# Splats and first channel mixing: another order of small operations, and one scaling moved from ScalarE to VectorE

**Profile.** The page is one execution under the profiler, slowest core; times in us unless marked ns, Lnnn a source line. Parts: engine busy times, 40 slices in busy tenths (PEclk is TensorE's granted clock), DMA queues, the critical chain, the costliest instruction groups (busy, mean ns, idle before and its releaser), DMA issues.

```text
span 99.4 us, 1969 instructions; the slowest of 8 cores (98.5 to 99.4 us)
## 1 busy us (share of the span) xinstructions
PE 91.0 (92%) x693; PEld 85.0 (86%) x693; DVE 73.1 (74%) x258; ACT 65.3 (66%) x142; POOL 8.9 (9%) x23
## 2 busy tenths in 40 slices
PE   5989999999999999999989999999999979798670
PEld 5857989999999998879969999999999958777460
DVE  5437578765599699867865986777999886865761
ACT  5167757745755582687358976887777558966850
POOL 1000000019000000048500000000000000210000
PEclk9999999999999999999999999999999999999999
DMA  2999999993000000000000000290000000000001
GB/s 59 130 268 310 320 313 314 363 333 127 0 10 0 0 0 0 0 7 0 0 0 0 0 3 3 64 297 15 0 0 0 7 0 0 0 0 0 0 0 56
DMA packets 2473, 7.45 MB, mean 75 GB/s; under 512 B 280, under 2 KB 800, under 8 KB 2336
## 3 DMA queue, kind: packets, MB, share of 16 engines
q1 hardware_dynamic: 2464, 7.33, 24.2%
HBM read 7.19 MB, written 0.14 MB: 74 GB/s over the span
## 4 chain that ended last, share of the span: by engine, by line
PE 78%; DVE 8%; DMA 7%; issue 2%; ACT 2%; SPq 2%; DVEq 0%
PE y L1066 15%; PE z L1000 8%; PE z L1001 8%; PE z L1002 8%; DMA w_raw<-w 7%; PE y L987 5%; PE y L1002 2%; PE y L1001 2%; PE y L1000 2%; PE z L1008 2%; PE y L1161 2%; PE z L1096 1%; DVE xh L551 1%; PE z L1231 1%; DVE stat L538 1%
## 5 line engine op out<-in xcount | busy, mean ns | idle before, releaser
L413 ACT ACTIVATE hidden<-z,early_params 128x256 f32<-128x256 f32 x72 | 30.0, 471 | 14.4 <-PE z L1002 13.1
L1000 PE MATMUL z<-xT_hi,w_hi 128*128 128x256 f32 x64 | 19.3, 301 | 0.1
L1001 PE MATMUL z<-xT_lo,w_hi 128*128 128x256 f32 x64 | 18.0, 281 | 0.0
L1002 PE MATMUL z<-xT_hi,w_lo 128*128 128x256 f32 x64 | 17.9, 280 | 0.0
L1066 PE MATMUL y<-w_raw,hidden 128*128 128x128 f32 x136 | 16.5, 275 | 0.0
L1066 PEld LDWEIGHTS y<-w_raw,hidden 128*128 128x128 f32 x136 | 15.9, 192 | 0.1
L1000 PEld LDWEIGHTS z<-xT_hi,w_hi 128*128 128x128 f32 x64 | 12.1, 189 | 0.5 <-issue 0.5
L1001 PEld LDWEIGHTS z<-xT_lo,w_hi 128*128 128x128 f32 x64 | 12.1, 189 | 0.1
L1002 PEld LDWEIGHTS z<-xT_hi,w_lo 128*128 128x128 f32 x64 | 12.1, 188 | 0.0
L739 DVE TENSOR_TENSOR h_lo<-hidden,h_hi 128x512 fp32r<-128x512 f32 x14 | 9.6, 689 | 2.1 <-ACT h_hi L441 1.8
L987 PE MATMUL y<-w_hi 128*128 128x256 f32 x54 | 7.8, 292 | 0.0
(11 more groups left out here) (257 smaller groups left out, 187.3 us busy)
## 6 DMA issues: line engine op xcount, KB each, us to landing
w_raw<-w SPq DMA_DIRECT2D x8, 512.0 KB, 10.6
side_params<-side SPq DMA_DIRECT2D x1, 1221.0 KB, 15.0
w_raw<-w SPq DMA_DIRECT2D x2, 256.0 KB, 5.2
w_bc<-w_rows SPq DMA_DIRECT2D x1, 512.0 KB, 5.1
w_bc<-w_rows SPq DMA_DIRECT2D x1, 384.0 KB, 5.6
early_params<-early SPq DMA_DIRECT2D x1, 171.0 KB, 2.7
x_res<-x SPq DMA_DIRECT2D x1, 128.0 KB, 2.7
out<-x_res SPq DMA_DIRECT2D x2, 64.0 KB, 1.6
```

What stands on the lines that cost most here:

```text
L413: last = act.activation(h_of(q, i + n2), z[j % Z_BANKS][:, n2 * TOK:(n2 + 1) * TOK], ACT.Silu, bias=bias1(q, i + n2))
L1000: pe.matmul(dst, hi, m_hi, start=start, stop=False)
L1001: pe.matmul(dst, hi, m_lo, start=False, stop=False)
L1002: return pe.matmul(dst, lo, m_hi, start=False, stop=stop)
```

**Old kernel.**

| | us |
|---|---|
| time before, median of 3 executions (101.83 to 101.97) | 101.87 |
| profiled execution, its own time | 101.15 |
| its span, slowest core (cores 98.5 to 99.4) | 99.4 |
| TensorE matmuls busy | 91.0 (92%) |
| VectorE busy | 73.1 (74%) |
| ScalarE busy | 65.3 (66%) |
| GpSimd busy | 8.9 (9%) |

**Reference program.**

```python
def channel_mixing(x, W_r, W_k, W_v, mu_r, mu_k):       # x is layer-normed, [tokens, 128]
    x_prev = shift_by_one_token(x)
    xr = mu_r * x + (1.0 - mu_r) * x_prev
    xk = mu_k * x + (1.0 - mu_k) * x_prev
    r = sigmoid(xr @ W_r.T)
    return r * (square(relu(xk @ W_k.T)) @ W_v.T)

def splats(x, p, log_scales, amp, Wv, Wo):              # x is layer-normed; 64 splats p
    d2 = maximum(sum(x * x) + sum(p * p) - 2.0 * x @ p.T, 0.0)
    gauss = amp * exp(-0.5 * d2 / exp(log_scales) ** 2)  # [tokens, 64]
    attn = gauss @ gauss.T
    attn = attn / (sum(attn, -1) + EPS)
    return (attn @ (x @ Wv)) @ Wo
```

**Modification.** For the first channel mixing (`o` = 0) VectorE instead of ScalarE scales tile 0 by `mu_r`, between its two copies into `xT_pad`; ScalarE scales the other three tiles, with a semaphore of its own. In the splats TensorE takes the norms of tile 1 ahead of the distance of tile 0, the values of tile 0 ahead of the distance of tile 1, and tile 0's and tile 1's parts of the sum ahead of the second turn of `l_Et`. VectorE takes minimum and value copy tile by tile.

```diff
--- before.py
+++ after.py
@@ -39,6 +39,9 @@
 W_BC_PARTS = ((0, E // 2), (E // 2, E - 1))
 
 SPLIT_BUFS = 3
+
+
+MU_BY_DVE = (0, 0)
 
 
 PLAIN_FIRST = (0, 1)
@@ -259,7 +262,7 @@
             sem(n) for n in ("a_relu_made", "a_negabs", "a_exp", "a_ln", "a_side", "a_delta", "a_decay", "a_drive", "a_scan"))
         a_Dx, a_skip_made, a_hC_made, a_out_mm = sem("a_Dx"), sem("a_skip_made"), sem("a_hC_made"), sem("a_out_mm")
 
-        r_mu_made, r_mixed_made = sem("r_mu_made"), sem("r_mixed_made")
+        r_mu_dve, r_mu_act, r_mixed_made = sem("r_mu_dve"), sem("r_mu_act"), sem("r_mixed_made")
         r_xT, r_k_mm, r_r_mm, r_relu_made, r_sq_made, r_gate_made, r_v_mm, r_sum = (
             sem(n) for n in ("r_xT", "r_k_mm", "r_r_mm", "r_relu_made", "r_sq_made", "r_gate_made", "r_v_mm", "r_sum"))
 
@@ -472,9 +475,11 @@
             def channel_mixing(o):
 
                 for t in range(TILES):
+                    if (o, t) == MU_BY_DVE:
+                        continue
                     act.wait_ge(r_xT, TILES * o + t + 1)
                     act.activation(tile(r_mu, t), xT_pad[:, t * P + 1:(t + 1) * P + 1], ACT.Copy, scale=sp_("mu_r"))\
-                        .then_inc(r_mu_made, 1)
+                        .then_inc(r_mu_act, 1)
                 for t in range(TILES):
                     act.wait_ge(r_k_mm, TILES * o + t + 1)
                     act.activation(tile(r_relu, t), r_k[t][:, 0:P], ACT.Relu).then_inc(r_relu_made, 1)
@@ -901,8 +906,15 @@
                 for t in range(TILES):
                     dve.wait_ge(ln_T, TILES * LN_R[o] + t + 1)
                     dve.tensor_copy(xT_pad[:, t * P + 1:(t + 1) * P + 1], xh_T[t][:, 0:P]).then_inc(r_xT, 1)
-                for t in range(TILES):
-                    dve.wait_ge(r_mu_made, TILES * o + t + 1)
+                    if (o, t) == MU_BY_DVE:
+                        dve.wait_ge(r_xT, TILES * o + t + 1)
+                        dve.tensor_scalar(tile(r_mu, t), xT_pad[:, t * P + 1:(t + 1) * P + 1], sp_("mu_r"), None, ALU.mult)\
+                            .then_inc(r_mu_dve, 1)
+                for t in range(TILES):
+                    if (o, t) == MU_BY_DVE:
+                        dve.wait_ge(r_mu_dve, 1)
+                    else:
+                        dve.wait_ge(r_mu_act, TILES * o + t)
                     dve.scalar_tensor_tensor(tile(r_mixed, t), xT_pad[:, t * P:(t + 1) * P], one_minus[:, 1:2],
                                              tile(r_mu, t), ALU.mult, ALU.add).then_inc(r_mixed_made, 1)
                 for t in range(TILES):
@@ -925,12 +937,12 @@
                     dve.wait_ge(ln_T, TILES * LN_L + t + 1)
                     dve.tensor_copy(tile(l_xT, t), xh_T_dve[t][:, 0:P]).then_inc(l_xT_made, 1)
 
-                for t, b in enumerate(l_dist):
+                for t in range(TILES):
                     dve.wait_ge(l_dt_mm, t + 1)
-                    dve.tensor_scalar(l_dt[:, t * S:(t + 1) * S], b[:, 0:S], 0.0, None, ALU.min).then_inc(l_dt_made, 1)
-                for t, b in enumerate(l_val):
+                    dve.tensor_scalar(l_dt[:, t * S:(t + 1) * S], l_dist[t][:, 0:S], 0.0, None, ALU.min)\
+                        .then_inc(l_dt_made, 1)
                     dve.wait_ge(l_v_mm, t + 1)
-                    dve.tensor_copy(l_v[:, t, 0:P], b[:, 0:P]).then_inc(l_v_made, 1)
+                    dve.tensor_copy(l_v[:, t, 0:P], l_val[t][:, 0:P]).then_inc(l_v_made, 1)
                 dve.wait_ge(l_B_mm, 1)
                 dve.tensor_copy(l_B[0:S, :], l_sum[0:S, 0:P + 1]).then_inc(l_B_made, 1)
                 for t in range(TILES):
@@ -1269,23 +1281,28 @@
                     pe.matmul(l_val[t][:, 0:P], tile(l_xT, t), l_moving[:, S:S + P], start=True, stop=True)\
                         .then_inc(l_v_mm, 1)
 
+                def E_turned(t):
+                    pe.wait_ge(l_Et_made, t + 1)
+                    pe.transpose(l_ET[t][0:S, 0:P], l_Et[:, t * S:(t + 1) * S], ident).then_inc(l_E_mm, 1)
+
+                def splat_sum(t):
+                    pe.wait_ge(l_Et_made, t + 1)
+                    pe.wait_ge(l_v_made, t + 1)
+                    return pe.matmul(l_sum[0:S, 0:P + 1], l_Et[:, t * S:(t + 1) * S], l_v[:, t, :], start=t == 0,
+                                     stop=t == TILES - 1)
+
                 turned(0)
                 norms(0)
                 turned(1)
+                norms(1)
                 distance(0)
-                norms(1)
+                values(0)
                 distance(1)
-                values(0)
                 values(1)
-
-                for t in range(TILES):
-                    pe.wait_ge(l_Et_made, t + 1)
-                    pe.transpose(l_ET[t][0:S, 0:P], l_Et[:, t * S:(t + 1) * S], ident).then_inc(l_E_mm, 1)
-                for t in range(TILES):
-                    pe.wait_ge(l_v_made, t + 1)
-                    last = pe.matmul(l_sum[0:S, 0:P + 1], l_Et[:, t * S:(t + 1) * S], l_v[:, t, :], start=t == 0,
-                                     stop=t == TILES - 1)
-                last.then_inc(l_B_mm, 1)
+                E_turned(0)
+                splat_sum(0)
+                splat_sum(1).then_inc(l_B_mm, 1)
+                E_turned(1)
                 pe.wait_ge(l_B_made, 1)
                 for t in range(TILES):
                     pe.wait_ge(l_E_made, t + 1)
```

**Estimate beforehand.** It took two short stages near the end as bound by a chain of small operations passed between TensorE, VectorE and ScalarE, with no engine full. 101.87 - 0.16 (splats) - 0.01 (channel mixing) = 101.70 us, between 101.42 and 101.98.

**Effect.** Change in run time: -0.5%.

| | before | after |
|---|---|---|
| time, median of 21 executions each | 101.83 us | 101.29 us |
| ratio, 95% interval | | 0.995 (0.9928 to 0.9972) |
| profiled execution, its own time | 101.15 | 100.92 |
| its span, slowest core | 99.4 | 99.1 |
| start of the first mixing's first normed tile to start of VectorE's last operation, range over the 8 cores | 16.18 to 16.19 | 15.50 to 15.53 |

A forecast was written before the change was run, and what follows sets the result against it.

The forecast's parts named there:

- the sum itself: Whole kernel: 101.87 us less 0.16 in the splats and 0.01 in the channel mixing, giving 101.70 us.
- The channel mixing, 0.01 predicted: First channel mixing: VectorE scaling tile 0 instead of ScalarE gains 0 to 0.05 us, 0.01 at the likeliest.
- VectorE's scaling of tile 0 would push the second copy by up to 0.1: First channel mixing: the scaling, about 0.3 long, fills an idle 0.22 between VectorE's copies, moving the second by up to 0.1.
- ScalarE's second scaling would therefore start hardly earlier: First channel mixing: without tile 0, ScalarE's scaling of tile 1 starts hardly earlier, since the second copy is late.
- The splats, 0.16 predicted: Splats: the sum that VectorE copies out comes at about 89.72 instead of 89.88, 0.16 us gained.
- only tile 1's passes left behind its value copy: Splats, sum: tile 0's two passes run ahead; only tile 1's two stay behind the copy of tile 1's values.
- TensorE's work up to the first turn stays the same: Splats: tile 1's norms cost distance 0 about 0.2, but TensorE's work up to the first turn is the same.
- the 0.50 assumed: Splats: two passes of the sum to the copy that reads it, say 0.50, against 0.69 for four passes.
- The way to the other side: Splats and channel mixing: TensorE's wait for GpSimd's norms plus a delayed second key product, together 0.25 us, giving 102.12 us.

**Why the prediction was too small.**

The prediction was 101.70 us, 0.17 us faster, between 101.42 and 101.98. The kernel took 101.29 us, about 0.54 us less than before. On all eight cores the stretch from the first channel mixing's first normed tile to VectorE's last operation fell by 0.67 us, from 16.19 to 15.52.

**Main cause, missed altogether: a stall of VectorE's instruction stream in the second channel mixing, 0.36 of the 0.67 us.** The failed step was the sum itself. It had a gain in the splats and one in the first channel mixing, the two stages that the diff touches, and put the second channel mixing at no change without a reason. There, before the change, VectorE issued the first gated product 0.42 us behind the record of its last wait, where it is 0.07 in the first channel mixing of all seven kernels. Which instruction is hit depended on how many stand ahead of it. With one VectorE memset at the start of the old kernel split in two, and nothing else, the stretch fell from 16.19 to 15.83. With the whole change but one memset fewer, so that VectorE's stream was as long as before, it rose from 15.52 to 15.86. The span averaged over cores and executions moved alike: 0.35 us shorter for the split memset (interval 0.07 to either side), 0.73 for the whole change, 0.32 for the whole change with one memset fewer. The channel mixing part alone had the gain; the splats part alone, which keeps the length, had not. That is shown. What makes the place one is not shown. That VectorE goes there from one fetched block to the next was the author's guess, from the packet of 8,192 bytes of instructions: it starts 1.07 to 1.34 us behind VectorE's wait for the value product in the old kernel and 1.35 to 1.66 ahead of it in the three kernels whose VectorE stream is one instruction longer. No run ties the packet to the stall: in the old kernel it starts 0.64 to 0.91 behind the start of the late product (96.90 against 96.26 on core 7), and with one instruction fewer, where the late operation is another one, it starts 1.11 to 1.21 behind the same wait.

The size of the packet's jump can be told in VectorE's waits that have a record of their own. In the three kernels with the longer stream the packet starts 1.30 to 1.61 us behind the record of the last such wait ahead of the value product's (on core 7 of the changed kernel 94.00 against 92.69), in the other four 1.06 to 1.38 behind the value product's (on core 7 of the old kernel 96.90 against 95.84). So one instruction more brings it forward by one such wait, and not by the time of one instruction. It comes ahead of work that is still to begin: on core 1 of the changed kernel it started at 94.28, when the last four of VectorE's operations between the two waits, from 94.48 on, had not begun. Why the stall cost 0.36 where it hit the gated product, 0.08 one operation further on and nothing in the kernels with one instruction more (3.15 for the stage) was not shown either.

**The channel mixing, 0.01 predicted, 0.13 measured.** The failed step was that VectorE's scaling of tile 0 would push the second copy by up to 0.1 and that ScalarE's second scaling would therefore start hardly earlier. The copy moved by 0.03: one operation of 0.28 to 0.29 us follows another at 0.20, as the scaling at 82.45 and the copy at 82.65 show, since their recorded times overlap. And ScalarE's second scaling had not waited for the copy, which ended at 82.50; it had waited for ScalarE's first scaling, which could start only at 82.39, after a table load that began at 81.09 and took 1.28. Without the first one, the second started 0.13 sooner (82.97, where 82.69 + 0.41 = 83.10 was its old place, since the changed kernel's times in this stage stand 0.41 later). The gain reaches the gated product through TensorE's order: tile 1's receptance product waits for what comes of that scaling and began 0.15 sooner against the same landmark, and tile 0's value product stands behind it and began 0.12 sooner. With the channel mixing part alone this stage took 3.30 instead of 3.43.

**The splats, 0.16 predicted, 0.19 measured: close by luck, by errors that nearly cancel.** The mechanism, only tile 1's passes left behind its value copy, was right. The failed step was that TensorE's work up to the first turn stays the same, which held tile 1's value copy at its old place. By the timelines (the changed kernel's times stand 0.28 later in this stage) TensorE began tile 1's value product 0.22 sooner: at 88.53, where 88.47 + 0.28 = 88.75 was its old place. Before, tile 1's distance began at 87.92, just behind VectorE's copy of its input, which ended at 87.86; after, it began at 88.36 with that copy ended at 88.15, since norms, distance and values of other tiles fill the wait. No run took this apart. So the value copy started 0.16 sooner, and the sum was copied 0.27 sooner (3.33 instead of 3.60). Against it, the prediction had no term for the second turn of `l_Et` behind the sum. It is not free: with its copy on ScalarE it ends after the sum's copy, the second output product waits for it, and 0.08 was given back. Two passes of the sum alone took longer than the 0.50 assumed: about 0.55, to 89.89 from the record of TensorE's wait for the value copy at 89.34, which stands 0.04 behind that copy's end at 89.30. Part of that is a new wait. Before, the weight load of the first pass has the wait for the copy in its own record and began at 89.19, the copy having ended at 89.18; in the changed kernel the wait has that record of its own ahead of the load, which began at 89.42, 0.12 behind the copy's end. On all eight cores this distance is 0.11 to 0.12 in the three kernels with the new order in the splats and 0.00 to 0.01 in the four with the old one. The terms add up: 0.16 + 0.16 - 0.05 - 0.08 = 0.19.

**The way to the other side did not come.** The prediction feared that TensorE would wait for GpSimd's norms of tile 1 and that VectorE's scaling would delay the second key product, together 0.25 us. The norms of tile 1 ahead of the distance of tile 0 put off the first minimum by 0.13 (88.29 against 87.88 + 0.28), not on the path that ends the sum, and the second copy was late by 0.03.

The range was too narrow below because it covered errors in the terms of the sum, not a term that the sum did not have. With the stall kept (one memset fewer) the change was worth 0.33 in the stretch: twice the 0.17 forecast, but inside the range.

**What to carry to other kernels.**

Before costing a change to a chain of small operations, look through all that follows it for an operation that starts late although its inputs are there, and compare its distance from its true producer with that of its twin in another stage (here 0.85 us against 0.50). Here one instruction more or less moved such a stall (3.51 us for the stage against 3.15), so the measured gain of a part can hold time, here 0.35 us, that belongs to the place of the instructions in the stream; one instruction without effect at the start of that engine's stream, and the trace read stage by stage, separate the two. When an engine's queue is freed of an operation, ask first what the next one was really waiting for: its input or its own engine.

**What the runs showed of the hardware.**

- A stall of 0.35 us at a fixed place of VectorE's instruction stream, the same on eight cores within 0.02 us, seen in three kernels whose stream ahead of it was equally long (3.51 us for the stage) and gone in three that were one longer (3.15). One shorter, it showed as 0.08, in one execution. It did not come with ScalarE's stream or with the new order: a split memset alone took it away.
- The profile named a releaser for idle time that no releaser caused: in the kernel before, core 7, "0.60 <-PE y L1241" stood for 0.25 of real waiting and 0.35 of stall. The distance from the true producer, 0.85 instead of 0.50, gave it away.
- A packet of 8,192 bytes of instructions follows VectorE's stream: 4.14 to 4.46 us behind the second mixing's first normed tile in the four kernels of the old length or one shorter, 1.42 to 1.73 in the three that were one longer.
- The time of the slowest core could not resolve parts of 0.2 to 0.5 us in ten or eleven executions each (the intervals all held 1). One trace resolved them to 0.02, since in this stretch the cores repeat each other almost exactly, and the span averaged over the eight cores resolved them to about 0.1 in the same executions.
